# Softmax of the cross attention: sixteen exponentials with a summing output on ScalarE in place of one exponential between a subtraction and a sum on VectorE

**Profile.** How to read it: one execution, slowest core, us unless ns; L and a number is a source line. 1 busy time by engine, 2 the same in 40 slices (tenths; PEclk the granted TensorE clock), 3 DMA queues, 4 the chain that set the end, 5 groups by cost and what they waited for, 6 DMA issues and landing times. The chain is left out here.

```text
span 1281.0 us, 16698 instructions
## 1 busy us (share of the span) xinstructions
PE 1122.4 (88%) x4650; PEld 741.4 (58%) x4651; DVE 819.4 (64%) x1240; ACT 685.7 (54%) x1335; POOL 848.0 (66%) x420
## 2 busy tenths in 40 slices
PE   6999987998998998998998996677842999999998
PEld 3445444455456446446445544345531999999997
DVE  2004868988988998889989879995526222222222
ACT  2247883773873773784684684552310544444442
POOL 0006979988979979979979889893203355555553
PEclk9999978988988988988989989789975999999999
DMA  5016555211323312223312223200990111111111
GB/s 160 17 56 191 134 152 159 51 45 55 99 67 99 99 34 67 98 68 99 98 35 66 66 56 110 82 17 17 346 256 23 42 50 53 49 53 52 53 54 29
DMA packets 77832, 107.55 MB, mean 84 GB/s; under 512 B 14836, under 2 KB 51449, under 8 KB 76624
## 3 DMA queue, kind: packets, MB, share of 16 engines
q1 hardware_dynamic: 70912, 90.86, 23.9%
q0 software_dynamic: 5616, 14.43, 3.9%
q10 hardware_dynamic: 1248, 1.60, 0.3%
HBM read 85.63 MB, written 22.15 MB: 84 GB/s over the span
## 5 line engine op out<-in xcount | busy, mean ns | idle before, releaser
L506 POOL TENSOR_TENSOR arena<-arena 128x2048 f32<-128x2048 f32 x64 | 290.0, 4532 | 30.3 <-issue 17.9
L496 POOL TENSOR_TENSOR arena<-arena 128x2048 f32<-128x2048 f32 x64 | 303.7, 4752 | 2.8
L1298 PE MATMUL mm<-arena 128*128 128x512 f32 x512 | 225.2, 592 | 0.4 <-ACT arena L693 0.3
L672 ACT ACTIVATE decay_banks<-arena,a_neg 128x512 f32<-128x512 f32 x256 | 173.7, 688 | 43.1 <-DVE arena L1002 38.7
L993 DVE TENSOR_TENSOR_SCAN decay_banks<-decay_banks,arena 128x512 f32<-128x512 f32 x128 | 151.8, 1216 | 27.4 <-ACT decay_banks L672 16.6
L1002 DVE TENSOR_TENSOR arena<-decay_banks,arena 128x512 f32<-128x512 f32 x256 | 166.2, 674 | 0.0
L1298 PEld LDWEIGHTS mm<-arena 128*128 128x128 f32 x512 | 95.8, 189 | 113.6 <-issue 111.3
L993 DVE TENSOR_TENSOR_SCAN decay_banks<-decay_banks,carry,arena 128x512 f32<-128x512 f32 x128 | 158.9, 1272 | 1.5 <-ACT decay_banks L672 1.4
L1334 PE MATMUL pa<-g_att,xn2T 128*128 128x512 f32 x256 | 139.7, 697 | 12.1 <-DVE probs L1020 11.3
L1777 PE MATMUL mm<-arena,hidT 128*128 x624 | 141.2, 379 | 0.8 <-DVE ys L1818 0.8
L1777 PEld LDWEIGHTS mm<-arena,hidT 128*128 128x128 f32 x624 | 115.5, 190 | 15.3 <-issue 1.2
(11 more groups left out here) (169 smaller groups left out, 1717.4 us busy)
## 6 DMA issues: line engine op xcount, KB each, us to landing
arena<-bc_dram SPq DMA_DIRECT2D x64, 512.0 KB, 4.9
arena<-in_L_ffn_w SPq DMA_DIRECT2D x16, 1024.0 KB, 12.6
xa<-in_x SPq DMA_DIRECT2D x8, 512.0 KB, 3.6
xr<-in_x SPq DMA_DIRECT2D x8, 512.0 KB, 5.5
g_dram<-probs SPq DMA_DIRECT2D x16, 256.0 KB, 3.3
u_dram<-probsT SPq DMA_DIRECT2D x8, 512.0 KB, 4.6
g_att<-g_dram SPq DMA_DIRECT2D x4, 1024.0 KB, 4.8
u_att<-u_dram SPq DMA_DIRECT2D x4, 1024.0 KB, 5.6
```

Of the source, the lines that this page charges most:

```text
L496: nc.gpsimd.tensor_tensor(hb[:, k % HB], u, ring[:, n % RING, 0:1, :].broadcast_to([P, MB, T]), ALU.mult).then_inc(dbu_ready, 1)
L506: nc.gpsimd.tensor_tensor(y[:, c % 2], y[:, c % 2], hb[:, state_no(c, n) % HB], ALU.add).then_inc(y_added, 1)
L672: nc.scalar.activation(slot_bank(i), delta[:, c % 2, m], ACT.Exp, scale=a_neg[:, m, n:n + 1]).then_inc(slot_full, 1)
L1298: last = nc.tensor.matmul(dst[:], w_conv[:, tap, k, m * P:(m + 1) * P], xnT[:, k, (f % 2) * T + tap:(f % 2) * T + tap + T], start=(tap + k ...
```

**Timings so far.**

- measured time, median of 2 runs: 1285.32 us (1283.72 to 1286.91)
- the profiled execution's own time: 1283.09 us
- its span: 1281.0 us
- TensorE busy: 1122.4 us (88%)
- TensorE weight loads busy: 741.4 us (58%)
- VectorE busy: 819.4 us (64%)
- ScalarE busy: 685.7 us (54%)
- GpSimd busy: 848.0 us (66%)

**Reference program.**

```python
def _L0_xattn_ref(x, context, Wq, Wk, Wv, Wo, bo):
    ...
    scores = jnp.einsum('bqhd,bmhd->bqhm', Q, K) * SCALE   # H = 16 heads, M = 64 columns each
    attn = jax.nn.softmax(scores, axis=-1)
    out = jnp.einsum('bqhm,bmhd->bqhd', attn, V)
...
x = x + _L0_attn_ref(_layernorm(x, axis=-1), ...)
x = x + _L0_xattn_ref(_layernorm(x, axis=-1), ctx_1024, ...)
x = x + _L0_ffn_ref(_layernorm(x, axis=-1), ...)
```

**Modification.** VectorE keeps the maximum and multiplies it by minus the scale (128x16). ScalarE no longer waits for a difference in `probs`: it reads the scores from `pa` by sixteen exponentials of 128x64, one for each head, each with that head's negated maximum as bias and the sum of the head as a second output. The subtraction (128x1024) and the sum (128x1024 to 128x16) of VectorE are gone; `pa` is given back by the last of the sixteen exponentials.

```diff
--- before.py
+++ after.py
@@ -219,7 +219,8 @@
     xn3 = xa
     xn3T = sb("xn3T", [P, KD, T])
     row_max = sb("row_max", [P, H])
-    row_sum = sb("row_sum", [P, H])
+    minus_max = sb("minus_max", [P, H])
+    row_sum = sb("row_sum", [P, 2, H])
     row_inv = sb("row_inv", [P, 2, H])
 
 
@@ -278,8 +279,8 @@
     dbu_ready, h_ready, carry_ready = sem("dbu_ready"), sem("h_ready"), sem("carry_ready")
     y_init, y_added, y_ready = sem("y_init"), sem("y_added"), sem("y_ready")
     g_in, u_in = sem("g_in"), sem("u_in")
-    max_ready, exp_ready, sum_ready, inv_ready, probs_ready = (sem(n) for n in (
-        "max_ready", "exp_ready", "sum_ready", "inv_ready", "probs_ready"))
+    max_ready, minus_ready, inv_ready, probs_ready = (sem(n) for n in (
+        "max_ready", "minus_ready", "inv_ready", "probs_ready"))
     x2_stored, xn3_stored = [sem("x2_stored0"), sem("x2_stored1")], sem("xn3_stored")
 
     SOFTPLUS = MB + 2
@@ -763,8 +764,17 @@
             def exponentials(a, j):
                 if not 0 <= a < NC:
                     return
-                act.wait_ge(pa_free, PA[a, "scores", j] + 1)
-                nc.scalar.activation(probs[:, j % 2], probs[:, j % 2], ACT.Exp, scale=SCALE).then_inc(exp_ready, 1)
+                act.wait_ge(minus_ready, TJ * a + j + 1)
+                wait(act, inv_ready, TJ * a + j - 1)
+                if a or j >= 2:
+                    act.wait_ge(mm_full, MM[(a, "tp", j - 2, 1) if j >= 2 else (a - 1, "tp", j + 2, 1)] + 1)
+                else:
+                    act.wait_ge(g_stored[j], 16 * KD * (HC // 2))
+                for h in range(H):
+                    last = nc.scalar.activation(probs[:, j % 2, h * M:(h + 1) * M], pa[:, h * M:(h + 1) * M], ACT.Exp,
+                                                scale=SCALE, bias=minus_max[:, h:h + 1],
+                                                accum_out=row_sum[:, j % 2, h:h + 1])
+                last.then_inc(pa_free, 1)
 
             def probs_out(a, j, i):
                 if not 0 <= a < NC:
@@ -1009,33 +1019,22 @@
                 nc.vector.tensor_reduce(row_max[:], pa[:].rearrange("p (h m) -> p h m", m=M), AX.X,
                                         ALU.max).then_inc(max_ready, 1)
 
-            def less_max(a, j):
+            def turn_sign(a, j):
                 if not 0 <= a < NC:
                     return
                 dve.wait_ge(max_ready, TJ * a + j + 1)
-                if a or j >= 2:
-                    dve.wait_ge(mm_full, MM[(a, "tp", j - 2, 1) if j >= 2 else (a - 1, "tp", j + 2, 1)] + 1)
-                else:
-                    dve.wait_ge(g_stored[j], 16 * KD * (HC // 2))
-                nc.vector.tensor_tensor(probs[:, j % 2].rearrange("p (h m) -> p h m", m=M),
-                                        pa[:].rearrange("p (h m) -> p h m", m=M),
-                                        row_max[:, :, None].broadcast_to([P, H, M]),
-                                        ALU.subtract).then_inc(pa_free, 1)
-
-            def row_sums(a, j):
-                if not 0 <= a < NC:
-                    return
-                dve.wait_ge(exp_ready, TJ * a + j + 1)
-                wait(dve, inv_ready, TJ * a + j)
-                nc.vector.tensor_reduce(row_sum[:], probs[:, j % 2].rearrange("p (h m) -> p h m", m=M),
-                                        AX.X, ALU.add).then_inc(sum_ready, 1)
+                if j:
+                    dve.wait_ge(pa_free, PA[a, "scores", j - 1] + 1)
+                elif a:
+                    dve.wait_ge(pa_free, PA[a - 1, "scores", TJ - 1] + 1)
+                nc.vector.tensor_scalar(minus_max[:], row_max[:], -SCALE, None, ALU.mult).then_inc(minus_ready, 1)
 
             def row_inverse(a, j):
                 if not 0 <= a < NC:
                     return
-                dve.wait_ge(sum_ready, TJ * a + j + 1)
+                dve.wait_ge(pa_free, PA[a, "scores", j] + 1)
                 wait(dve, probs_ready, TJ * a + j - 1)
-                nc.vector.reciprocal(row_inv[:, j % 2], row_sum[:]).then_inc(inv_ready, 1)
+                nc.vector.reciprocal(row_inv[:, j % 2], row_sum[:, j % 2]).then_inc(inv_ready, 1)
 
             def residual(a, j):
                 if not 0 <= a < NC:
@@ -1080,12 +1079,11 @@
             def step(c):
                 advance(c, 6, 2)
                 row_inverse(c - 1, 2)
-                less_max(c - 1, 3)
+                turn_sign(c - 1, 3)
                 advance(c, 6, 3)
                 delta_sum(c + 1)
                 times_c(c, 6, 1)
                 residual(c - 1, 0)
-                row_sums(c - 1, 3)
                 times_c(c, 6, 2)
                 row_inverse(c - 1, 3)
                 advance(c, 7, 0)
@@ -1137,10 +1135,9 @@
                 advance(c + 1, 3, 1)
                 advance(c + 1, 3, 2)
                 times_c(c + 1, 3, 1)
-                less_max(c, 0)
+                turn_sign(c, 0)
                 times_c(c + 1, 3, 2)
                 advance(c + 1, 3, 3)
-                row_sums(c, 0)
                 times_c(c + 1, 3, 3)
                 advance(c + 1, 4, 0)
                 advance(c + 1, 4, 1)
@@ -1151,11 +1148,10 @@
                 row_maxima(c, 1)
                 refine1(c + 3)
                 advance(c + 1, 4, 2)
-                less_max(c, 1)
+                turn_sign(c, 1)
                 route_out(c - 1)
                 advance(c + 1, 4, 3)
                 times_c(c + 1, 4, 2)
-                row_sums(c, 1)
                 advance(c + 1, 5, 0)
                 row_inverse(c, 1)
                 times_c(c + 1, 4, 3)
@@ -1166,12 +1162,11 @@
                 row_maxima(c, 2)
                 times_c(c + 1, 5, 1)
                 times_c(c + 1, 5, 2)
-                less_max(c, 2)
+                turn_sign(c, 2)
                 advance(c + 1, 6, 0)
                 times_c(c + 1, 5, 3)
                 advance(c + 1, 6, 1)
                 times_c(c + 1, 6, 0)
-                row_sums(c, 2)
                 row_maxima(c, 3)
 
             dve.wait_ge(xa_in, 16)
```

**After the run.** The kernel now needs 7.5% more time.

The kernel after took 1381.88 us (1381.45 to 1382.3, 2 runs) against 1285.32 us before: 1.075 times as long (95% interval 1.069 to 1.081). The profiled execution's span went from 1281.0 to 1379.7 us.

The account below looks back on a forecast made before the run. ScalarE was taken to become the bound in each chunk's dense stretch, growing it by about 11.8 us; eight chunks make 94 us, and 1285 + 94 gives about 1380 us, with a range of 1312 to 1435 us.

Parts of the forecast that it names:

- ScalarE's longer pass: Softmax tiles on ScalarE: sixteen exponentials for one add 3.9 us per tile, 15.8 us per chunk.
- ScalarE's price: Sixteen 128x64 exponentials with sums on ScalarE: 5.0 us a tile taken, between 3.7 and 6.3.
- its middle value: The 5.0 us per tile taken for the sixteen on ScalarE, between 3.7 and 6.3 us.
- the dense stretch: The 40 us holding a chunk's four exponentials: ScalarE, with 4.0 us free, becomes the bound; grows about 11.8 us.
- the light part: The part of a chunk outside its dense stretch: may take back some of the loss; no size given.
- VectorE's saving: Subtraction and sum leave VectorE: about 2.3 us net per tile, 9 us a chunk, turning into waiting for decay tiles.
- The other side: Sixteen near 3 us, VectorE giving back most of 9 us a chunk: about 1235 us; faster by over 2%, chance 0.05.

Follow-up runs that it names:

- the padded sixteen: Sixteen summing exponentials in place, subtraction back on VectorE releasing the scores' tile, plus four 128x128 ScalarE copies per tile, against the kernel before: 1317.68 us, 1.027.

**Why the prediction had the time right and the main cause wrong.**

**The time.** Forecast were about 1380 us, with a range of 1312 to 1435; measured were 1381.88, against 1285.32 before. The agreement is partly luck, since the forecast put all of its 94 us on ScalarE's longer pass, and the measured 97 us have three causes, of which this is not the largest.

**ScalarE's price: nearly right.** Forecast were 5.0 us a tile for the sixteen exponentials with their sums, between 3.7 and 6.3; the trace shows 4.65 us, at 0.29 us each, for one exponential of 1.06 us before. The forecast had 0.23 us for an exponential and, in its middle value, 0.08 us for the sum, half of the 0.163 us of a small operation. The parts measured 0.211 us, with the summing output left out, and 0.08 us for the read of the accumulator, which overlaps with its neighbours. The Trainium skill, in "ScalarE: Activation LUTs", section "What ACT_TABLE_LOAD costs", gives 280 ns + 0.833 ns a column for an activation with a bias column, and an overlap of about 93 ns between neighbours. By that rule, 64 columns would follow at about 240 ns, an estimate from that page; here they followed at 211, so the trace agrees within 30 ns.

**The step that failed: what the longer pass does to the chunk, and what the held tile does beside it.** The forecast was that ScalarE becomes the bound of the dense stretch of each chunk, that VectorE then waits for decay tiles, and that the stretch grows by 11.8 us in each of eight chunks. That the light part takes some of it back, and that the scores' PSUM tile is held longer, were named and entered the sum as nothing. With ScalarE occupied for 4.73 us a tile but the tile given back by VectorE's subtraction, the kernel took 1317.68 us, 1.027 times the time before: about 35 us and not 94. The growth of the dense stretch itself was forecast well: in that kernel the four tiles of a chunk took 49.5 us and not 38.4, 11.1 us more, in the mean of the first six chunks (52.7 after the change, with the tile held as well), and VectorE's wait for decay tiles went from 5.2 to 70.6 us. But the time from there to the next chunk's tiles fell from 60.4 to 54.0 us, and in the eighth chunk, which has no scan beside it, the four tiles took only 3.2 us more. What made the light part shorter was not separated; VectorE's sums, 38.7 us, are gone in that kernel too.

**The main cause: the scores' tile is held until the last exponential.** There is one such tile. In the kernel before it came free after a subtraction of 1.2 us; after the change it waits for VectorE's negation, for ScalarE's turn and for 4.65 us of exponentials. TensorE works its list in order, so it stands still at the next scores, and what comes behind them waits with it: its wait there went from 11.3 to 90.5 us, and VectorE's wait for the scores from 34.9 to 100.5 us, more than its wait for decay tiles, from 5.2 to 40.9. Two runs that differ only in the place of the release show it. With sixteen exponentials in place and the tile given back by the subtraction the kernel took 1305.78 us (1.018 times before); given back by the last exponential it took 1353.08 us (1.056). In the kernel before, moving the release to VectorE's sum, with no other edit, cost 2.6%.

**Where the held tile shows plainest: the last chunk.** There the four tiles took 20.1 us before and 44.0 after, 23.9 us of the 97, with ScalarE busy for only half of the time. With the padded sixteen and the early release they took 23.3. TensorE stood 5.30, 4.59 and 5.58 us before the scores, 13.0 us more in all than before, and the eight matmuls behind each wait took 5.88, 6.51 and 6.34 us and not 3.67, 7.7 us more; with 3.6 us more for the last tile's exponentials this accounts for the whole. The granted clock in these three groups was 0.62, 0.56 and 0.58, so for a part of each it was at the lower of the two levels (1.2 and 2.4 GHz); in the chunk before the change it was 1.00. Over the kernel the score matmuls took 782 ns in the mean and not 697. They took 698 ns with sixteen exponentials and the early release, and 742 with the late one. As another group of matmuls became faster, TensorE's busy time rose by only 15.1 us.

**VectorE's saving: mostly lost, for a reason nobody priced.** Forecast were 2.3 us a tile net, 74 us in 32 tiles. The negation was taken as a small multiplication. It took 0.11 to 3.41 us, 41.8 us in all, and VectorE's busy time fell by 24.9 us. With the negation made with one operand in PSUM, the 32 took 4.7 us and VectorE's busy time was 61.4 us below that before the change; the kernel took 1367.7 us (1.068 times before, against 1.075). A long negation began at 564.82 us and ended at 568.20, just as an addition of GpSimd that ran from 563.63 to 568.16 was over; in the last chunk, where GpSimd adds nothing up, no negation took more than 0.18 us. The Trainium skill, in "SBUF — State Buffer", section "Who interferes with whom", says that VectorE and GpSimd share a pair of ports, that in some modes an instruction of VectorE needs it and whoever issued first keeps it for a whole instruction, and that `tensor_scalar` can enter such a mode; the trace agrees, with 41.8 us against 4.7. Most of what came back in that run was lost again to a longer wait for decay tiles (68.1 us and not 40.9), as the forecast had said of VectorE's saving.

**The sum, put together by runs.** Ratios to the kernel before: ScalarE's long pass with the tile given back early (and without VectorE's sum), 1.018 for 3.83 us a tile and 1.027 for 4.73; held tile on top of the 3.83 us, 1.056; the longer pass reading PSUM, without the subtraction and without the negation's stalls, 1.068; with the stalls, 1.075. How the 1.2% between 1.056 and 1.068 divides between the longer pass and the changed order of waits was not separated, and the last step is within the overlap of the intervals.

**The other side.** The case for about 1235 us needed the sixteen to run near 3 us, ScalarE's work to slide into the light part, and most of VectorE's saving to count. They ran at 4.65 us, and the saving did not count.

**What to carry to other kernels.**

Before work moves from the engine that releases a buffer to one that takes longer over it, ask who waits for the buffer: with a single PSUM tile and an in-order engine behind it, a later release can cost more than the added work (here 47 us for the release, about 24 us for the work). Look at the last pass of a pipeline, too: where nothing runs beside the chain, every wait in it counts in full. One wide activation split by heads is paid by the piece (here 0.21 us for 64 columns from PSUM with a bias column, 0.08 us more with a sum, against 1.06 us for the whole 1024), so the fusion must take away more than that on a path that counts. A tiny operation between two float32 SBUF operands on VectorE can wait for GpSimd's running instruction; look at its longest duration, not only at its median.

**What the hardware showed that was not expected.**

- The summing output of an activation is a second instruction in the trace (188 to 342 ns as recorded), but adds only 0.08 us to the pace. In a run of them the recorded durations of the exponentials grow (0.31 to 0.40 us over one tile) while they still start every 0.29 us: the pace is read from starts or from the group's busy time, not from the mean duration.
- Exponentials of 64 columns with a sum follow at 0.24 us when they read SBUF without a bias column and at 0.29 us when they read PSUM with one.
- A negation of 128x16 on VectorE took up to 3.41 us after the change, and with the sum back on VectorE up to 4.36 us with a median of 2.04 us, while GpSimd's additions take 4.5 us. With one operand in PSUM the longest took 0.17 us.
- TensorE's waits of 4.59 to 5.58 us in the last chunk were each followed by eight matmuls at a granted clock of 0.56 to 0.62, 5.88 to 6.51 us and not 3.67: the wait for a buffer was paid a second time by slower matmuls behind it. With the early release the three groups of that chunk took 3.67, 3.67 and 3.63 us behind waits of at most 1.00 us. A slow group need not have such a wait before it: one of the kernel before took 5.96 us (from 562.52 us, granted clock 0.66 from 558 to 568 us), although TensorE had been idle for only 1.0 us in the 10 us before it.
